# Two-layer cross attention: other engines make the low parts of the first sample's operands, and theta comes before M

## The diff under test

It acts on the first sample alone. VectorE takes x's low part and, in two halves, wk's; GpSimd takes wq's and no longer x's or wk's, and starts only when the mask row is done. ScalarE casts phi and g and evicts theta ahead of the transposed context. VectorE scales w_w between the two evictions of phi and g, and makes the mask's constants behind wk's low part. TensorE takes the transposes of w_w and theta ahead of M, and the counts of `keep_warm` change. In the first turn the moves of K's first half stand ahead of the cast of its second half.

```diff
@@ semaphores
-        wq_low = sem("wq_low", 0)
+        wk_low = sem("wk_low", 0)
...
-        CUT_LOW = {n: CUT[n] - (n > 0) * len(stage[1]) for n in (0, 2, 3)}
+        CUT_LOW = {n: CUT[n] - CUT[0] for n in (1, 2, 3)}
@@ sync
             sp.wait_ge(w_high[0], 1)
-            sp.wait_ge(w_low[0], CUT_LOW[0])
+            sp.wait_ge(wk_low[0], 2)
             load_weight(3)
@@ gpsimd
-            x_low(0)
...
                 if cb is None:
-                    cut_low(0)
+                    pool.wait_ge(mask_row_done[0], 1)
+                    cut_low(1)
                     cut_low(2)
@@ scalar
             normalise(0)
+            for i in range(2):
+                after(act, pg32_done, 0, i + 1)
+                act.activation(gpv[:, 2 * i:2 * i + 2, :, 0, :],
+                               pg32[:, 2 * i:2 * i + 2, :].rearrange("p m (w c) -> p m w c", w=2), ACT.Copy
+                               ).then_inc(pgH_done[0], 1)
             cut_high(0)
+            theta_high(0)
             a_transposed_out(0, None)
-            theta_high(0)
...
                 if projects and not attends:
+                    for j in range(4):
+                        k_move(0, j)
                     k_high(1)
                 for k in range(8, 12):
                     exp(k)
-                    if projects:
+                    if projects and attends:
                         k_move(0, k - 8)
@@ vector
-            (the four instructions that make mask_row)
+            after(dve, xH_done, 0, 1)
+            dve.tensor_tensor(xs[:, 1, :], xin[:, :, :].rearrange("p k n -> p (k n)"),
+                              xs[:, 0, :].bitcast(F32), ALU.subtract).then_inc(xL_done[0], 1)
             phi_g_out(0, 0)
-            phi_g_out(0, 1)
-            for i in range(2):
-                phi_g_cast(0, i)
-                first_phi_g_low(i)
             dve.wait_ge(setup_g[0], 1)
...
             for k in range(KC):
                 dve.tensor_scalar(s_ww[:, k, :], s_ww[:, k, :], bn_scale[:, k:k + 1], None,
                                   ALU.mult).then_inc(ww_scaled[0], 1)
+            phi_g_out(0, 1)
             dve.tensor_copy(thw[:, 0, :, :], s_th).then_inc(small_high[0], 1)
...
+            for i in range(2):
+                first_phi_g_low(i)
...
+            def first_wk_low(i):
+                dve.wait_ge(w_high[0], CUT[0])
+                dve.tensor_tensor(wk[:, 1, 2 * i:2 * i + 2, :], stage[0][0][2][:, 2 * i:2 * i + 2, :],
+                                  wk[:, 0, 2 * i:2 * i + 2, :].bitcast(F32), ALU.subtract).then_inc(wk_low[0], 1)
+
+            def mask_constants():
+                (the four instructions that make mask_row)
...
                 if nb is not None:
+                    if cb is None:
+                        first_wk_low(0)
                     after(dve, M_full, nb, 1)
...
                     if cb is None:
                         ww_transposed_out()
-                        a_low(nb, [0])
+                        theta_low(nb)
...
                 if cb is None:
-                    theta_low(nb)
-                    a_low(nb, [1])
+                    a_low(nb)
+                    first_wk_low(1)
+                    mask_constants()
                     dve.wait_ge(gate_done[0], 1)
-                    dve.wait_ge(w_high[0], CUT[1])
-                    dve.tensor_tensor(wq[:, 1, :, :], stage[1][0][2], wq[:, 0, :, :].bitcast(F32),
-                                      ALU.subtract).then_inc(wq_low[0], 1)
@@ tensor
             a_transposed(0, None)
-            keep_warm(10)
...
-                            pe.wait_ge(w_low[0], CUT_LOW[0])
+                            pe.wait_ge(wk_low[0], 2)
...
-                            pe.wait_ge(wq_low[0], 1)
+                            pe.wait_ge(w_low[0], CUT_LOW[1])
...
                 if not attends:
-                    m_product()
-                    keep_warm(4)
                     ww_transposed()
                     pe.wait_ge(small_low[0], 2)
                     theta(0)
+                    m_product()
+                    keep_warm(14)
+                    a_product()
+                    keep_warm(10)
+                    w_y()
                     keep_warm(6)
-                    a_product()
-                    keep_warm(8)
-                    w_y()
                     k_tile(0)
```

More of the change, by code:

```diff
@@ L723, in _ @@
             dve.tensor_tensor(bn_shift[:, :], bn_tmp[:, :], vec[:, V_BET:V_BET + KC], ALU.add).then_inc(setup_bn[0], 1)
+            def first_wk_low(i):
[3 more added lines that the diff above has]
+            def mask_constants():
+                dve.tensor_scalar(rec[0:B, :], mask8[:, :], 1.0, MASKED, ALU.subtract, ALU.mult).then_inc(mask_done[0], 1)
+                dve.wait_ge(mask_done[0], 1)
+                dve.tensor_reduce(no_key[:, :], rec[0:B, :], AX.X, ALU.max).then_inc(mask_done[0], 1)
+                dve.wait_ge(mask_done[0], 2)
+                dve.tensor_scalar(no_key[:, :], no_key[:, :], MASKED, None, ALU.mult).then_inc(mask_done[0], 1)
+                dve.wait_ge(mask_done[0], 3)
+                dve.tensor_scalar(mask_row[:, :], rec[0:B, :], no_key[:, 0:1], None, ALU.add).then_inc(mask_row_done[0], 1)
             def ww_transposed_out():
```

## The program it belongs to

```python
# per sample: x, x_2 are (C=256, N=512); CI=128; 16 heads of 32
phi, g, theta = conv1x1(phi_w, x_2), conv1x1(g_w, x_2), conv1x1(theta_w, x)
W  = theta.T @ phi / N;  y = (W @ g.T).T          # kernel: M = phi g^T / N, A = w_w M
x1 = bn(conv1x1(w_w, y)) + x
a  = layer_norm(x_2, ln_gamma, ln_beta)
Q, K, V = x1 @ Wq.T, a @ Wk.T, a @ Wv.T           # 256 x 512 each
attn = softmax(mask(Q K^T * 32**-0.5))            # per head, 256 x 256
out  = x1 + tanh(gate) * ((attn V) @ Wo.T)
```

## The kernel as it stood

| | before |
|---|---|
| median of 3 runs | 771.5 us (771.19 to 772.34) |
| the profiled execution: time / span | 771.48 us / 769.6 us |
| mean granted TensorE clock | 0.995 |
| PE busy in the span | 752.9 us (98%) |
| DVE, ACT, POOL busy in the span | 587.5 us (76%), 517.6 us (67%), 355.6 us (46%) |
| x's low part on POOL (L365, 128x1024) | from 9.82 us, 2.38 us |
| the context's low part on DVE (L689, 128x1024) | from 6.37 us, 1.22 us |
| last transposed A out of PSUM and cast on ACT (L480, L486) | done at 17.82 us |

### One profiled run, no edit

How to read it: one execution, slowest core, us unless ns; L and a number is a source line. 1 busy time by engine, 2 the same in 40 slices (tenths; PEclk the granted TensorE clock), 3 DMA queues, 4 the chain that set the end, 5 groups by cost and what they waited for, 6 DMA issues and landing times.

```text
span 769.6 us, 17826 instructions
## 1 busy us (share of the span) xinstructions
PE 752.9 (98%) x6024; PEld 642.4 (83%) x6024; DVE 587.5 (76%) x1016; ACT 517.6 (67%) x870; POOL 355.6 (46%) x363
## 2 busy tenths in 40 slices
PE   6988999999999999999999999999999999999998
PEld 6877888888889888888888889888888888889875
DVE  7667777867878687777968778787787968787686
ACT  5576867667585766867667585776758677586733
POOL 4354455445445453455455445553444545445501
PEclk9999999999999999999999999999999999999999
DMA  8341513224141332413224142322513134150221
GB/s 272 93 114 41 127 57 87 54 69 123 56 110 49 94 79 69 123 56 89 49 74 118 56 123 61 85 63 69 123 56 96 43 88 105 63 130 30 58 56 56
DMA packets 33686, 64.73 MB, mean 84 GB/s; under 512 B 7410, under 2 KB 9090, under 8 KB 31618
## 3 DMA queue, kind: packets, MB, share of 16 engines
q1 hardware_dynamic: 33666, 64.46, 30.8%
HBM read 21.90 MB, written 8.40 MB: 39 GB/s over the span
## 4 chain that ended last, share of the span: by engine, by line
PE 91%; DVE 3%; DMA 2%; ACT 1%; SPq 1%; issue 1%; ACTq 0%; DVEq 0%
PE D L916 23%; PE C L916 22%; PE E L916 11%; PE ST L1079 8%; PE PV L1103 8%; PE ST L1042 5%; PE PV L1113 3%; PE D L1042 3%; PE PV L975 2%; PE C L1000 2%; PE D L925 2%; DMA qst<-qst 1%; SPq L255 1%; PE PV L1056 1%; ACT kst L541 1%
## 5 line engine op out<-in xcount | busy, mean ns | idle before, releaser
L420 POOL TENSOR_TENSOR pts<-pt 128x256 f32<-128x256 f32 x240 | 174.9, 742 | 216.8 <-ACT pt L515 142.6
L515 ACT ACTIVATE pt<-ST 128x512 f32<-128x512 f32 x248 | 138.9, 587 | 106.4 <-PE ST L1079 106.4
L753 DVE RECIPROCAL rec<-PV 128x256 f32<-128x256 f32 x62 | 109.0, 1758 | 26.1 <-PE PV L1113 22.2
L809 DVE TENSOR_REDUCE nmx<-ST 128x2 f32<-128x512 f32 x160 | 106.7, 683 | 11.6 <-PE ST L1042 10.4
L916 PE MATMUL C<-wv,cs 128*128 128x512 f32 x384 | 109.3, 396 | 0.0
L916 PE MATMUL D<-cs,wk 128*128 128x256 f32 x768 | 101.1, 281 | 0.0
L916 PE MATMUL D<-xs,wq 128*128 128x256 f32 x768 | 100.7, 281 | 0.0
L916 PE MATMUL E<-wo,os_ 128*128 128x512 f32 x360 | 99.7, 399 | 0.1
L1079 PE MATMUL ST<-qst,kst 99*128 99x256 f32 x496 | 96.5, 292 | 0.0
L916 PEld LDWEIGHTS D<-cs,wk 128*128 128x128 f32 x768 | 95.0, 188 | 0.2
L916 PEld LDWEIGHTS D<-xs,wq 128*128 128x128 f32 x768 | 94.9, 188 | 0.0
(11 more groups left out here) (123 smaller groups left out, 1219.2 us busy)
## 6 DMA issues: line engine op xcount, KB each, us to landing
cin<-ctx SPq DMA_DIRECT2D x16, 512.0 KB, 3.7
xin<-x SPq DMA_DIRECT2D x16, 512.0 KB, 4.5
kst<-ks SPq DMA_DIRECT2D x128, 64.0 KB
kst<-kst SPq DMA_DIRECT2D x32, 256.0 KB
qst<-gp SPq DMA_DIRECT2D x128, 64.0 KB
qst<-qst SPq DMA_DIRECT2D x32, 256.0 KB
out<-res SPq DMA_DIRECT2D x15, 512.0 KB, 3.0
pt<-wkT SPq DMA_DIRECT2D x1, 1024.0 KB, 8.0
```

The source lines that it names most:

```text
L420: pool.tensor_tensor(pts[:, k % 4, :], pt[:, k % 8, 0:C], pt[:, k % 8, C:2 * C], ALU.add).then_inc(pts_done[0], 1)
L515: act.activation(pt[:, k % 8, :], TB[k % len(TB)][:, :], ACT.Exp, scale=SCALE).then_inc(exp_done[0], 1)
L753: dve.reciprocal(rec[:, :], src[:, C:2 * C]).then_inc(rec_done[0], 1)
L809: dve.tensor_reduce(nmx[:, :, n], SB[n][:, :].rearrange("p (a s) -> p a s", a=2), AX.X, ALU.max, negate=True).then_inc(max_done[0], 1)
```

## On the chip

The kernel now needs 0.79% less time.

The kernel after takes 765.93 us as the median (765.61 to 766.27), the kernel before 771.92 us beside it; the ratio is 0.9921, with a 95% interval of 0.9903 to 0.9938. That is about 6 us less. The span of the profiled execution fell from 769.6 to 763.8 us, the mean granted clock rose from 0.995 to 0.998, and PE's busy time went from 752.9 to 750.2 us.

What follows compares the result with a forecast made beforehand. It took TensorE, 98% busy in the steady pipeline, as the bound, so early gains shift the end once. Q's 5.4 us less about 0.4 for row copies made 5.0 us off, 771.5 to 766.5 us, range 765.3 to 769.0.

Steps and rivals of the forecast that it cites:

- what is gained ahead of the steady pipeline is a shift, once: Ahead of the steady pipeline (TensorE 98% busy): what the first sample's projections gain reaches the end once, as a shift.
- w_w's scaling is held by GpSimd's pass: VectorE's chain before K: two 128x128 scalings take 4.83 us, held up by GpSimd's 4.53 us pass over wk.
- K was put at 22 us: First sample's projections: wk's low part ready at about 22 us, so K starts there instead of at 27.50.
- Q at 28.6: First sample's projections: Q can start at 28.6 us instead of 34.02, a gain of 5.4 us.
- GpSimd's wq at an end of 27.8: GpSimd, after the mask row at 23.2 us: wq takes about 4.6 us, ending just before Q can start.
- the row copies: SyncE's chain behind Q's gain, starting from K's second half: gives back about 0.4 us.
- The rival that was named, GpSimd's wq at 8.1 us: GpSimd's wq ends at 32.4 us, Q gains 1.6, time 770.3 us, no change; within 0.2% was given 0.08.

## Review

### Why the prediction was right

**The main cause.** The kernel before let GpSimd make wk's low part, a pass of 4.53 us, while VectorE worked through the chain that leads to K. A cast or a scaling of a tile from SBUF to SBUF, or a subtraction of two SBUF tensors, that VectorE began beside such a pass ended only behind it: two scalings took 4.83 us in place of 0.48. The change gives that pass to VectorE, where it takes 1.23 and 1.22 us in two halves, and lets GpSimd begin its own only when the mask's row is done, at 22.90 us, by which time the chain to K is over. With that exchange alone (wk's low part to VectorE, wq's to GpSimd and only behind wk's), and everything else as before, the kernel took 767.72 us beside 771.69, and K started at 23.09 us in place of 27.50; that is 4.0 of the 6.0 us. With the whole change but for that exchange and GpSimd's wait it took 774.76 us, which is more than the kernel before. With the whole change but for GpSimd's wait it took 773.95 us.

On this the Trainium skill, "SBUF — State Buffer", section "Who interferes with whom", says that VectorE and GpSimd share a pair of SBUF ports, that an operation of VectorE in a two-port mode (which copies, casts and scalings can enter) or with two SBUF inputs contends for it with a GpSimd operation that reads SBUF, and that the one that comes first holds it for its whole instruction. The traces agree: subtractions of two SBUF tensors took 4.47 us in place of 0.68 and 5.55 in place of 1.22, while an operation that reads one of its operands from PSUM kept its 0.74 us. They agree on who waits, too: GpSimd's tiny power of 128x2 took 1.35 us in place of 0.69 where VectorE's 1.23 us subtraction had begun first.

**The step "what is gained ahead of the steady pipeline is a shift, once" held.** K moved by 5.81 us, Q by 5.65 and the end of the span by 5.8; from 95 us on PE was busy for 661.65 of 663 us.

**The step "w_w's scaling is held by GpSimd's pass" was right, and too narrow.** The scaling is only the first operation that the pass met. When in the kernel before GpSimd was made to wait until M was split, the scaling took 0.48 us, the same pass held the transposed context's low part for 4.47 us, and the kernel took 772.4 us: nothing gained. In one execution of the kernel before, with more transposes of the identity behind M, wk landed a little earlier and the pass held M's input for 4.87 us. The prediction came out because the change happens to remove every such meeting of GpSimd's passes with the chain from 14 us to K, and not only the one that it named; as far as its reading of the wait goes, that was luck.

**The terms of the sum.** K was put at 22 us and came at 21.69, Q at 28.6 and came at 28.37, GpSimd's wq at an end of 27.8 and came at 27.51. The sum said 5.0 us off and 766.5 us; the medians say 6.0 and 765.93. One term was mis-sized: the row copies were to give back 0.4 us. The scores of the second half of the heads, which wait for the last of these copies, started at 44.78 us in place of 50.66, 5.88 us earlier, so nothing was given back. The copies of K's half 0 do start only 5.4 us earlier, but the chain runs through ScalarE's moves of K's half 1, which SyncE waits for: that copy was issued at 37.83 in place of 43.52, 5.69 earlier, and the last copy landed in 3.33 us in place of 3.63.

**What the rest of the change adds.** The exchange alone left about 1.8 us to the whole by the medians (767.72 against 765.93, from different comparisons). With the order undone, M ahead of theta and the eviction of theta behind the transposed context, the kernel took 767.24 us, 1.3 more than the whole change: TensorE then waits 1.52 us for M's inputs, M runs at a granted clock of about 0.53 and theta of about 0.67 (2.05 and 2.26 us in place of 1.12 and 1.67), and A waits behind them. That run lacks the transposes of the identity that stood ahead of M in the kernel before, so the 1.3 us may not be those of the order alone. The part of the granted clock isn't settled: the kernel before with 32 transposes of the identity behind M in place of 4 took 770.63 us, ratio 0.9987 (0.9968 to 1.0005), which allows at most some 2.5 of the 6 us and so excludes that it was the main cause. With the exchange alone the first cast of phi and g still took 0.99 us in place of 0.42 beside GpSimd's pass over x; the whole change moves that pass to VectorE and the cast to ScalarE. These two, the new place of the mask's constants, the counts of `keep_warm` and the order of the moves of K were not tried by themselves, so how the rest divides among them stays open.

**The rival that was named, GpSimd's wq at 8.1 us, rested on a wrong reading.** The 4.07 us of its 128x1024 pass beside VectorE's were taken as a slower rate and doubled. They are 2.4 us of work and a wait of about 1.7 for one instruction of VectorE that had started first, at 26.42 us against 26.90; in the changed kernel no operation of VectorE with two SBUF inputs ran beside wq's pass, which took 4.61 us. (The end of 32.4 us that the prediction gave for it adds up to 32.3, which changes nothing.)

### What to carry to other kernels

A long GpSimd pass over SBUF stops the casts and scalings within SBUF and the operations on two SBUF tensors that VectorE starts beside it until the pass ends, and a held operation shows in the trace as a long one, not as idle time: look for an operation that takes several times its usual duration and ends with a GpSimd pass. Operations that read PSUM, a reduction and a scaling of one element per partition were not held (0.74, 0.41 and 0.14 us, as without a pass). Where VectorE's operation begins first, it is GpSimd's that waits. To move the pass past the one operation that a profile shows held is not enough, as the next one is held instead; put it where VectorE has nothing of that kind that is urgent, or give it to VectorE, which made wk's low part in 2.45 us where GpSimd took 4.53. Such a wait is a length, not a rate, so it isn't scaled with the size of the operation.

### What was not expected of the hardware

A few operations of a few hundred nanoseconds are enough to lose several microseconds: the 16x256 scaling of the mask took 2.46 us in place of 0.27. And the hold-up seems to make the time uneven: the kernels in which an operation was held for several microseconds ranged over 2.4 to 5.4 us in 10 or more executions each (the kernel before over 4.4, 770.35 to 774.74), the kernel after and the two others without that over 0.7 to 1.6 in 4 each. In one execution an earlier landing of wk is seen to change which operation is held; that this makes the whole of the spread isn't shown, and 4 executions are few.
